# An embedding tower on one core: layers of the next-to-last blocks in other places, one set of loads on another queue, and stores of 27 partitions in place of 32

## The chip, the core and the metric

The kernel runs on one core of a Trainium2 chip. The metric is the device time of one execution in microseconds (us). Engines are named as the profile names them: PE (matrix multiplication, with PEld for its weight loads), DVE, ACT and POOL (vector, scalar and general engines), and SP, which only issues DMAs. SP, ACT and POOL each have a DMA queue of their own: in the profile q1 is SP's, q10 ACT's, q0 POOL's, and q8 carries PE's instructions.

## The reference

For each of 2048 samples 27 rows of 128 numbers are looked up in 27 tables, all pairs of them are multiplied (351 dot products), 16 dense numbers are added, and three layers follow.

```
e = jnp.stack([tbl_0[ids[:, 0]], ..., tbl_26[ids[:, 26]]], axis=1)   # 2048 x 27 x 128
z = the 351 products e[n, i] . e[n, j] with i < j
h = jnp.concatenate([z, dense_ctx], axis=1)                          # 367
h = jnp.maximum(h @ W_top1 + b_top1, 0.0)                            # 512
h = jnp.maximum(h @ W_top2 + b_top2, 0.0)                            # 256
y = h @ W_top3
```

## The kernel before

**Blocks and units.** The batch is cut into 8 blocks of 256 samples (two tiles of 128), numbered 0 to 7; block 7 is called LAST. The dot products of a block are made in 8 units of 32 samples. Unit `u` of block `b` is `dot_unit(b, u)`: 32 small matmuls (64 in the profile, since each float32 matmul is there as two, each with its weight load), which ACT copies out of PSUM in `empty_dots`. While the dots of one block run, the embedding rows of the next tile are brought in.

**Embeddings.** Sixteen features come by gathers: POOL issues 264 indirect DMAs (line 391) back to back, in groups of four. PE transposes a group (`tile_group`, line 710), ACT copies it into `emb`. The last group belongs to the last tile of block 7 and is used from unit 4 of block 7 on. The other 11 features come by masks that DVE makes and PE multiplies with the tables (`onehot`); for the last block these end before its unit 0 does.

**From dots to layers.** The dots of a block lie in SBUF with four groups of samples on 32 partitions each, of which 27 hold data. `dots_store` writes them to `dots_dram`, one DMA for each group, and `z_loads` reads them back in the order that layer 1 wants, in four DMAs. For blocks 0 to 5 ACT issues these loads (`load_z`, at unit 1 of the next block); it first waits for the stores to land (`dots_out`). For block 6 POOL issues them after its last gather. DVE splits the loaded numbers into high and low parts (`split_z`), PE runs `layer1` (36 matmuls in four parts `m`), ACT and DVE make the hidden values, PE runs `layer2` (24 matmuls) and `layer3`.

**The last block.** Its dots are stored in two halves: units 0 to 3 by four stores of SP, and units 4 to 7 by two stores of SP and two of ACT. POOL loads the first half back (line 405), SP (line 367) and POOL (line 409) the second. In its units stand layers 2 and 3 of block 5 (`LATE_LAYER2_AT`, `LATE_LAYER3_AT`). After its unit 7 come all of layers 1 and 2 of block 6, then `last_layer1` (36 matmuls, in the order of the three parts `c` of the input, each behind its split on DVE), `layer3` of block 6, `last_layer2`, and `layer3` of block 7.

Each engine works through its own instructions in order; semaphores hold an instruction until others have got far enough.

Of the kernel before, what the change touches and what calls it, by code (L numbers as in the profile page):

```python
# [15 lines left out]
FEATURES = 27  # L16
# [10 lines left out]
BLK = 256  # L27
# [3 lines left out]
QUAD = 4  # L31
NQ = BLK // QUAD
PAD = P // QUAD
# [58 lines left out]
M1, M2 = H1 // P, H2 // P  # L92
# [16 lines left out]

SPLIT_Z_AT, LAYER1_AT, SPLIT_H1_AT, LAYER2_AT, LAYER3_AT = 3, (3, 4, 5, 6), (5, 7), 7, 0  # L110

LATE_LAYER2_AT, LATE_LAYER3_AT = 2, 3

LOAD_Z_AT = 1

# [10 lines left out]
def build(nc, ids_gather, ids_onehot, dense, tables, w1, b1, w2, b2, w3, y):  # L126
# [6 lines left out]
    with ExitStack() as ctx:  # L133
# [73 lines left out]
        dots_out = [sem(f"dots_out{k}") for k in range(2)]  # L207
# [8 lines left out]
        z_split = sem("z_split")  # L216
# [15 lines left out]
        def dots_store(b, at, src, ng, s):  # L232

            dst = bass.AP(dots_dram.tensor, b * P * FEATURES * NQ + at + s * ng,
                          [[FEATURES * QUAD * ng, PAD], [QUAD * ng, FEATURES], [1, ng]])
            return dst, src[PAD * s:PAD * (s + 1), :].rearrange("p (j g) -> p j g", g=ng)

        def z_loads(b, at, cols, ng):

# [31 lines left out]
        def _(sp):  # L272
# [61 lines left out]
            for b in range(BLOCKS):  # L334
# [16 lines left out]
                if b + 2 < BLOCKS:  # L351
                    for f in range(IDB_RING):
                        load_idb(b + 2, f)

            for q in range(TILES):
                sp.wait_ge(dots_ps_empty, UNITS * LAST + UNITS_TILE * (q + 1))

                store_dots(LAST, q * P * LAST_HALF, dots[:, LAST % 2, q * LAST_HALF:(q + 1) * LAST_HALF],
                           NQ // TILES, last_out[q], range(QUAD) if q == 0 else range(QUAD // 2))
                if q == 0:  # L360
                    store_y(LAST - 2)
# [11 lines left out]
        @block.gpsimd  # L373
        def _(pool):
            nc.gpsimd.iota(cmp_i[:, :], pattern=[[1, CHUNKS]], base=0, channel_multiplier=CHUNKS
                           ).then_inc(cmp_iota, 1)
            nc.gpsimd.memset(ident[:, :], 0.0).then_inc(ident_zeroed, 1)
            pool.wait_ge(ident_zeroed, 1)
            nc.gpsimd.affine_select(out=ident[:, :], in_=ident[:, :], compare_op=ALU.not_equal, fill=1.0,
                                    base=0, pattern=[[-1, P]], channel_multiplier=1).then_inc(ident_ready, 1)  # L380
            pool.wait_ge(ident_ready, 1)
            pool.wait_ge(idx_in, 16)
            for t in range(NT):
                for g in range(groups(t)):
                    n = group(t, g)
                    if n >= RING:

                        pool.wait_ge(tile_ps_full, n - RING + 1)
                    for i in range(GROUP):
                        feature, at = SLOTS[group_slot(g) + i], GROUP * n + i  # L390
                        nc.gpsimd.indirect_dma_start(  # L391
                            rows[:, n % RING, i, :], None, tables[feature][:, :],
                            bass.IndirectOffsetOnAxis(idx[:, at:at + 1], 0)
                            ).then_inc(gathered[n % RING], 16)

            pool.wait_ge(z_split, 3 * (LAST - 1))
            pool.wait_ge(dots_out[(LAST - 1) % 2], 16 * QUAD * ((LAST - 1) // 2 + 1))
            for c, dst, src in z_loads(LAST - 1, 0, slice(0, BLK), NQ):
                nc.gpsimd.dma_start(dst, src).then_inc(late_z_in[c], 16)

            pool.wait_ge(z_split, 3 * LAST)
            nc.gpsimd.dma_start(*dense_load(LAST)).then_inc(late_dense_in, 16)
            pool.wait_ge(last_out[0], 16 * QUAD)
            for c, dst, src in z_loads_tile(0):
                nc.gpsimd.dma_start(dst, src).then_inc(late_z_in[c], 16)
            pool.wait_ge(last_out[TILES - 1], 16 * QUAD)
            for c, dst, src in z_loads_tile(TILES - 1):
                if c == 2:
                    nc.gpsimd.dma_start(dst, src).then_inc(last_z_in[c], 16)
# [150 lines left out]
        def _(dve):  # L560
# [38 lines left out]
            def split_z(b, c):  # L599
                if c == 0:  # L600
                    dve.wait_ge(dense_in, 16 * (b + 1))
                if b < LAST - 1:
                    dve.wait_ge(z_in[c], (32 if c == 2 else 16) * (b + 1))
                else:
                    dve.wait_ge(late_z_in[c], 32 if c == 2 else 16)
                nc.vector.tensor_copy(z_hi[0:K_ROWS[c], c, :], zT[0:K_ROWS[c], c, :]
                                      ).then_inc(z_hi_ready, 1)
                dve.wait_ge(z_hi_ready, 3 * b + c + 1)
                nc.vector.tensor_tensor(z_lo[0:K_ROWS[c], c, :], zT[0:K_ROWS[c], c, :],
                                        z_hi[0:K_ROWS[c], c, :].bitcast(f32), ALU.subtract  # L610
                                        ).then_inc(z_split, 1)

            def split_z_tile(q, c):
                if q == 0:
                    if c == 0:
                        dve.wait_ge(late_dense_in, 16)
                    dve.wait_ge(late_z_in[c], (32 if c == 2 else 16) * 2)
                else:
                    dve.wait_ge(last_z_in[c], 32 if c == 2 else 16)
                k, cols = K_ROWS[c], slice(q * P, (q + 1) * P)  # L620
                nc.vector.tensor_copy(z_hi[0:k, c, cols], zT[0:k, c, cols]).then_inc(z_hi_ready, 1)
                dve.wait_ge(z_hi_ready, 3 * (LAST + q) + c + 1)
                nc.vector.tensor_tensor(z_lo[0:k, c, cols], zT[0:k, c, cols], z_hi[0:k, c, cols].bitcast(f32),
                                        ALU.subtract).then_inc(z_split, 1)
# [58 lines left out]
        def _(pe):  # L683
# [134 lines left out]
            for b in range(BLOCKS):  # L818
                for u in range(UNITS):
                    t = TILES * b + u // UNITS_TILE + 1  # L820
                    for g in GROUPS_AT[u % UNITS_TILE]:
                        if t < NT and g < groups(t):
                            tile_group(t, g)
                    dot_unit(b, u)
                    if b < LAST:
                        for f, h in unit_parts(u):
                            onehot(b + 1, f, h)
                    if 1 < b < LAST and u == LAYER3_AT:
                        layer3(b - 2)
                    if b == LAST and u == LATE_LAYER2_AT:  # L830
                        layer2(b - 2)
                    if b == LAST and u == LATE_LAYER3_AT:
                        layer3(b - 2)
                    if 0 < b < LAST:
                        if u in LAYER1_AT:
                            layer1(b - 1, LAYER1_AT.index(u))
                        if u == LAYER2_AT and b < LAST - 1:
                            layer2(b - 1)

            for m in range(M1):  # L840
                layer1(LAST - 1, m)
            layer2(LAST - 1)
            last_layer1()
# [63 lines left out]
```

## Time and profile before

| what | before |
|---|---|
| time, median of 3 runs (lowest, highest) | 370.87 us (370.37, 372.69) |
| the profiled execution: its time, its span | 370.21 us, 368.2 us |
| PE busy / matmuls | 325.4 us (88%) / 6312 |
| POOL busy (264 gathers) | 260.5 us (71%) |
| DVE busy, ACT busy | 251.3 us (68%), 133.3 us (36%) |
| DMA | 46.38 MB in 58753 packets |

The profile shows one execution. Times in its rows are counted from the start of its span. A matmul's bar is longer than the distance to the next one, as matmuls overlap; the distance is what counts. Engines that wait show no bar.

### The profile page before, as it was taken

What the parts mean: (1) busy time and instruction counts of PE and PEld (TensorE: products, weight loads), DVE (VectorE), ACT (ScalarE), POOL (GpSimd) and SP (SyncE); (2) the same over time, 40 slices, a digit from 0 to 9 for tenths busy, and PEclk for the clock granted to TensorE, in tenths of its full rate; (3) what the DMA queues carried; (4) which work ended last, traced back from release to release, by engine and by line L of the source; (5) the groups of instructions that cost most, each with busy time, mean ns of one, the idle gap of its engine ahead of it and who ended that gap; (6) DMA issues with size and microseconds to landing.
All of it is one profiled execution on the core that took longest, in us unless ns stands there. A gap on an engine that the chain in (4) does not pass through costs nothing.

```text
span 368.2 us, 14389 instructions
## 1 busy us (share of the span) xinstructions
PE 325.4 (88%) x6312; PEld 300.7 (82%) x6312; DVE 251.3 (68%) x766; ACT 133.3 (36%) x236; POOL 260.5 (71%) x282
## 2 busy tenths in 40 slices
PE   0776778877899998999999999999999999976696
PEld 0765677776799988998999989999999999966695
DVE  3899579596867679665876689666876778720242
ACT  2454433532323532343433433333233343342322
POOL 5777777777777777777777777777777777777210
PEclk9999699999999999999999999999999999998999
DMA  6989955339534674338533664447534754263430
GB/s 171 243 214 233 212 155 103 75 85 190 142 83 93 134 159 118 81 85 190 141 83 95 147 160 101 95 101 166 138 82 95 183 135 98 72 132 103 71 72 0
DMA packets 58753, 46.38 MB, mean 126 GB/s; under 512 B 38652, under 2 KB 52587, under 8 KB 58692
## 3 DMA queue, kind: packets, MB, share of 16 engines
q1 hardware_dynamic: 45602, 25.17, 29.4%
q0 software_dynamic: 8912, 17.94, 21.1%
q10 hardware_dynamic: 4178, 2.38, 2.3%
q8 instruction: 49, 0.80, 0.9%
q14 instruction: 12, 0.10, 0.1%
HBM read 38.37 MB, written 7.09 MB: 123 GB/s over the span
## 4 chain that ended last, share of the span: by engine, by line
POOL 55%; PE 22%; issue 19%; DMA 3%; DVE 0%; ACT 0%; POOLq 0%
POOL rows L391 55%; PE onehot_ps L698 4%; PE onehot_ps L700 4%; PE dots_ps L726 4%; DMA rows<-tbl,idx 2%; PE mlp_ps L732 2%; PE mlp_ps L733 2%; PE mlp_ps L734 2%; PE tile_ps L710 2%; DMA idx<-ids_gather 1%; PE mlp_ps L781 0%; PE tile_ps L732 0%; PE onehot_ps L733 0%; PE onehot_ps L732 0%; PE tile_ps L734 0%
## 5 line engine op out<-in xcount | busy, mean ns | idle before, releaser
L391 POOL DMA_INDIRECT rows<-tbl,idx x264 | 253.3, 959 | 82.5 <-issue 79.9
L570 DVE TENSOR_SCALAR mask<-idb,cmp 125x256 fp32r<-125x256 int32 x672 | 209.0, 381 | 45.2 <-PE onehot_ps L700 35.3
L698 PE MATMUL onehot_ps<-mask,tab_hi 125*128 125x256 f32 x672 | 173.3, 297 | 20.4 <-DVE mask L570 10.3
L700 PE MATMUL onehot_ps<-mask,tab_lo 125*128 125x256 f32 x672 | 164.1, 282 | 0.0
L698 PEld LDWEIGHTS onehot_ps<-mask,tab_hi 125*128 125x128 f32 x672 | 128.2, 191 | 27.1 <-DVE mask L570 12.7
L700 PEld LDWEIGHTS onehot_ps<-mask,tab_lo 125*128 125x128 f32 x672 | 128.7, 192 | 0.0
L430 ACT COPY emb<-tile_ps 128x512 f32<-128x512 f32 x66 | 44.3, 671 | 60.4 <-PE tile_ps L710 53.9
L726 PEld LDWEIGHTS dots_ps<-emb 128*27 128x27 f32 x4096 | 46.3, 105 | 16.6 <-issue 13.7
L726 PE MATMUL dots_ps<-emb 128*27 128x27 f32 x4096 | 56.0, 194 | 3.5 <-issue 2.4
L421 ACT COPY emb<-onehot_ps 128x512 f32<-128x512 f32 (+1 forms) x46 | 36.5, 794 | 52.4 <-PE onehot_ps L700 52.4
L710 PE MATMUL tile_ps<-ident,rows 128*128 128x128 f32 x264 | 41.2, 279 | 13.7 <-DMA rows<-tbl,idx 13.6
L710 PEld LDWEIGHTS tile_ps<-ident,rows 128*128 128x128 f32 x264 | 30.4, 143 | 16.8 <-issue 16.6
L629 DVE SCALAR_TENSOR_TENSOR h_lo<-mlp_ps,h_hi 128x512 fp32r<-128x512 f32 x14 | 9.7, 692 | 38.0 <-ACT h_hi L465 38.0
L449 ACT COPY dots<-dots_ps 128x216 f32<-128x216 f32 x64 | 21.8, 340 | 22.0 <-PE dots_ps L726 21.6
L732 PE MATMUL mlp_ps<-z_hi,w_hi 125*128 125x256 f32 (+1 forms) x84 | 23.8, 283 | 1.4 <-issue 1.4
L465 ACT ACTIVATE h_hi<-mlp_ps 128x512 fp32r<-128x512 f32 x14 | 8.4, 597 | 42.5 <-PE mlp_ps L734 42.5
L734 PE MATMUL mlp_ps<-z_lo,w_hi 125*128 125x256 f32 (+1 forms) x84 | 23.7, 282 | 0.0
L733 PE MATMUL mlp_ps<-z_hi,w_lo 125*128 125x256 f32 (+1 forms) x84 | 23.6, 281 | 0.0
L732 PE MATMUL mlp_ps<-h_hi,w_hi 128*128 128x256 f32 x64 | 18.5, 290 | 0.7 <-DVE h_lo L629 0.7
L415 ACT CAST tab_hi<-emb 125x1024 fp32r<-125x1024 f32 x11 | 11.5, 1046 | 20.3 <-DMA emb<-tbl 20.3
L733 PE MATMUL mlp_ps<-h_hi,w_lo 128*128 128x256 f32 x64 | 18.2, 284 | 0.0
L734 PE MATMUL mlp_ps<-h_lo,w_hi 128*128 128x256 f32 x64 | 18.1, 283 | 0.0
(60 smaller groups left out, 170.4 us busy)
## 6 DMA issues: line engine op xcount, KB each, us to landing
idb<-ids_onehot SPq DMA_DIRECT2D x84, 128.0 KB
dots_dram<-dots SPq DMA_DIRECT2D x28, 216.0 KB
emb<-tbl SPq DMA_DIRECT2D x11, 448.0 KB
rows<-tbl,idx POOLq DMA_INDIRECT x264
zT<-dots_dram ACTq DMA_DIRECT2D x12, 117.0 KB
dots_dram<-dots SPq DMA_DIRECT2D x6, 108.0 KB, 3.2
zT<-dots_dram ACTq DMA_DIRECT2D x6, 104.0 KB
emb<-tbl SPq DMA_DIRECT2D x11, 52.0 KB
```

What stands on the lines that cost most here:

```text
L391: nc.gpsimd.indirect_dma_start(rows[:, n % RING, i, :], None, tables[feature][:, :], bass.IndirectOffsetOnAxis(idx[:, at:at + 1], 0)).then ...
L421: nc.scalar.copy(samples[b % 2][:, :, NG + a:NG + z], onehot_ps[:, pair(b, v) % 2, 0:(z - a) * BLK].rearrange("p (k b) -> p b k", k=z - a) ...
L430: nc.scalar.copy(samples[b % 2][:, q * P:(q + 1) * P, at:at + GROUP], tile_ps[:, n % 2, :].rearrange("p (k b) -> p b k", k=GROUP)).then_in ...
L449: nc.scalar.copy(dst[:, :, at:at + UNIT_Q], dots_ps[:, u % 2, 0:UNIT_Q * FEATURES].rearrange("p (c j) -> p j c", c=UNIT_Q)).then_inc(dots_ ...
L570: made = nc.vector.tensor_scalar(mask[0:VP, n % MASK_RING, c, :], idb[0:VP, k % IDB_RING, :], cmp[0:VP, at:at + 1], None, ALU.is_equal)
L698: nc.tensor.matmul(out, tab_hi[0:VP, f, at, :], mask[0:VP, k % MASK_RING, c, :], start=(at == 0), stop=False)
L700: done = nc.tensor.matmul(out, tab_lo[0:VP, f, at, :], mask[0:VP, k % MASK_RING, c, :], start=False, stop=(at == CHUNKS - 1))
L710: done = nc.tensor.transpose(tile_ps[:, n % 2, i * P:(i + 1) * P], rows[:, n % RING, i, :], ident[:, :])
L726: done = nc.tensor.matmul(dots_ps[PAD * s:PAD * s + FEATURES, u % 2, i * FEATURES:(i + 1) * FEATURES], sample, sample, start=True, stop=True)
L732: nc.tensor.matmul(out, w_hi, x_hi, start=first, stop=False)
L733: nc.tensor.matmul(out, w_lo, x_hi, start=False, stop=False)
L734: return nc.tensor.matmul(out, w_hi, x_lo, start=False, stop=last)
```

## The change

Four things are changed. Layers 2 and 3 of block 5 stand one unit earlier in block 7 (after units 1 and 2 in place of 2 and 3). The first half of layer 1 of block 6 (`m` 0 and 1, 18 matmuls) stands after unit 5 of block 7 in place of after unit 7. SP issues the four loads of block 6's inputs, behind its own stores of that block, and POOL no longer does. Every store of dots sends 27 partitions of a group in place of all 32.

```
-LATE_LAYER2_AT, LATE_LAYER3_AT = 2, 3
+LATE_LAYER2_AT, LATE_LAYER3_AT = 1, 2
+
+LATE_LAYER1_AT = 5
...
             dst = bass.AP(dots_dram.tensor, b * P * FEATURES * NQ + at + s * ng,
-                          [[FEATURES * QUAD * ng, PAD], [QUAD * ng, FEATURES], [1, ng]])
-            return dst, src[PAD * s:PAD * (s + 1), :].rearrange("p (j g) -> p j g", g=ng)
+                          [[FEATURES * QUAD * ng, FEATURES], [QUAD * ng, FEATURES], [1, ng]])
+            return dst, src[PAD * s:PAD * s + FEATURES, :].rearrange("p (j g) -> p j g", g=ng)
...
+            sp.wait_ge(dots_out[(LAST - 1) % 2], 16 * QUAD * ((LAST - 1) // 2 + 1))
+            for c, dst, src in z_loads(LAST - 1, 0, slice(0, BLK), NQ):
+                sp.dma_start(dst, src).then_inc(z_in[c], 16)
+
             for q in range(TILES):
                 sp.wait_ge(dots_ps_empty, UNITS * LAST + UNITS_TILE * (q + 1))
...
-            pool.wait_ge(z_split, 3 * (LAST - 1))
-            pool.wait_ge(dots_out[(LAST - 1) % 2], 16 * QUAD * ((LAST - 1) // 2 + 1))
-            for c, dst, src in z_loads(LAST - 1, 0, slice(0, BLK), NQ):
-                nc.gpsimd.dma_start(dst, src).then_inc(late_z_in[c], 16)
...
-                if b < LAST - 1:
-                    dve.wait_ge(z_in[c], (32 if c == 2 else 16) * (b + 1))
-                else:
-                    dve.wait_ge(late_z_in[c], 32 if c == 2 else 16)
+                dve.wait_ge(z_in[c], (32 if c == 2 else 16) * (b + 1))
...
+                    if b == LAST and u == LATE_LAYER1_AT:
+                        for m in range(M1 // 2):
+                            layer1(b - 1, m)
...
-            for m in range(M1):
+            for m in range(M1 // 2, M1):
                 layer1(LAST - 1, m)
```

On PE the first place is the middle of block 7, from the end of block 5's layer 2 to the start of block 6's layer 1. A row `dots_ps` with x32 is one unit, `tile_ps` x4 is one group of transposes, `h_hi` and `h_lo` rows are layer 2, `z_hi` and `z_lo` rows layer 1, `w_sb` layer 3. Before:

```order
L732 MATMUL mlp_ps<-h_hi,w_hi 128x256
L733 MATMUL mlp_ps<-h_hi,w_lo 128x256
L734 MATMUL mlp_ps<-h_lo,w_hi 128x256
L710 MATMUL tile_ps<-ident,rows 128x128 x4
L726 MATMUL dots_ps<-emb 27x27 x32
L781 MATMUL mlp_ps<-h,w_sb 1x64 x8
L726 MATMUL dots_ps<-emb 27x27 x128
L732 MATMUL mlp_ps<-z_hi,w_hi 128x256
```

The same place of the changed kernel, from the end of layer 2 of block 5 to the start of layer 1 of block 6:

```order
L732 MATMUL mlp_ps<-h_lo,w_hi 128x256
L708 MATMUL tile_ps<-ident,rows 128x128 x4
L724 MATMUL dots_ps<-emb 27x27 x32
L779 MATMUL mlp_ps<-h,w_sb 1x64 x8
L708 MATMUL tile_ps<-ident,rows 128x128 x4
L724 MATMUL dots_ps<-emb 27x27 x96
L730 MATMUL mlp_ps<-z_hi,w_hi 128x256
```

Layer 2 and layer 3 stand ahead of the last group of transposes, where before layer 2 stood ahead of it and layer 3 behind it, and three units (x96) follow that group before layer 1 begins, in place of unit 3, layer 3 and four more units. The other end of the inserted half of layer 1 is the last triple of its 18 matmuls, units 6 and 7, and the first triple of the second half:

```order
L730 MATMUL mlp_ps<-z_hi,w_hi 128x256
L731 MATMUL mlp_ps<-z_hi,w_lo 128x256
L732 MATMUL mlp_ps<-z_lo,w_hi 128x256
L724 MATMUL dots_ps<-emb 27x27 x64
L730 MATMUL mlp_ps<-z_hi,w_hi 128x256
L731 MATMUL mlp_ps<-z_hi,w_lo 128x256
L732 MATMUL mlp_ps<-z_lo,w_hi 128x256
```

The number of PE's instructions ahead of unit 4 of block 7 is the same in both; between unit 5 and unit 6 there are 18 matmuls more.

On SP the place is the end of its program, from the stores of block 6 on. Before:

```order
L312 DMA dots_dram<-dots 864x1x64 x4
L308 DMA zT<-dense 8x2x256
L312 DMA dots_dram<-dots 864x1x32 x4
L317 DMA y<-h 4x64
L312 DMA dots_dram<-dots 864x1x32 x2
L367 DMA zT<-dots_dram 117x1x128 x2
```

And in the changed kernel:

```order
L314 DMA dots_dram<-dots 729x1x64 x4
L310 DMA zT<-dense 8x2x256
L359 DMA zT<-dots_dram 117x1x256 x2
L359 DMA zT<-dots_dram 104x1x256
L359 DMA zT<-dots_dram 13x256
L314 DMA dots_dram<-dots 729x1x32 x4
L319 DMA y<-h 4x64
L314 DMA dots_dram<-dots 729x1x32 x2
L373 DMA zT<-dots_dram 117x1x128 x2
```

Four loads stand between the dense load of block 6 and the first stores of block 7, and each store has 729 runs (27 x 27) in place of 864 (32 x 27).

## Rows read from the trace of the kernel before

**Rows 1.** Waits, POOL: line waited for: us in total, times, longest.

```profile
POOL rows L391 <- issue: 79.9, 262, 0.3
POOL rows L391 <- PE tile_ps L710: 0.3, 1, 0.3
```

**Rows 2.** Timeline, POOL, end of its gathers: start, us, instruction, idle before.

```profile
331.37 0.94 POOL L391 DMA_INDIRECT rows<-tbl,idx  x1 [0.30 <-issue]
...
336.37 0.94 POOL L391 DMA_INDIRECT rows<-tbl,idx  x1 [0.30 <-issue]
337.32 2.40 POOL L399 DMA_DIRECT2D zT<-dots_dram  x4
```

**Rows 3.** Timeline, PE, block 7 and what follows.

```profile
334.93 1.09 PE L710 MATMUL tile_ps<-ident,rows 128*128 128x128 f32 x4 [3.06 <-DMA rows<-tbl,idx]
...
340.49 0.60 PE L710 MATMUL tile_ps<-ident,rows 128*128 128x128 f32 x4
...
341.97 1.53 PE L726 MATMUL dots_ps<-emb 128*27 128x27 f32 x138
345.36 1.48 PE L726 MATMUL dots_ps<-emb 128*27 128x27 f32 x118 [1.86 <-issue]
...
349.48 0.28 PE L732 MATMUL mlp_ps<-z_hi,w_hi 125*128 125x256 f32 x1 [1.37 <-issue]
...
356.52 0.28 PE L732 MATMUL tile_ps<-z_hi,w_hi 125*128 125x256 f32 x1
```

**Rows 4.** Windows: stretch, length, busy us and count by engine, PEclk, DMA share, GB/s.

```profile
331.87:334.93 3.06, 0.00 (x1) 0.03 (x1) 0.00 (x0) 0.34 (x1) 2.34 (x3) 1.00 0.35 87
334.93:338.34 3.41, 3.41 (x74) 3.02 (x75) 0.00 (x0) 1.02 (x2) 2.91 (x4) 0.50 0.24 61
345.36:349.48 4.12, 2.75 (x127) 2.60 (x128) 0.00 (x0) 0.68 (x2) 1.48 (x3) 1.00 0.49 78
349.48:352.72 3.24, 3.24 (x28) 3.24 (x27) 0.69 (x1) 0.60 (x1) 0.82 (x2) 1.00 0.88 164
...
343.39:346.80 3.41, 1.55 (x131) 1.38 (x119) 0.00 (x0) 0.68 (x2) 0.17 (x1) 1.00 0.86 135
348.53:352.25 3.72, 2.77 (x24) 2.77 (x24) 0.69 (x1) 0.60 (x1) 1.77 (x4) 1.00 0.96 170
```

**Rows 5.** DMA by queue, 342.95:343.10, then 347.15:347.30: packets, MB, share of 16 engines.

```profile
q8 instruction: 1, 0.02, 38.3%
...
q8 instruction: 1, 0.02, 39.9%
```

**Rows 6.** DMA by queue: whole page, then 348.2:356, then 343.35:346.85.

```profile
q10 hardware_dynamic: 4178, 2.38, 2.3%
...
q10 hardware_dynamic: 1760, 0.22, 19.2%
...
q1 hardware_dynamic: 3528, 0.44, 81.7%
```

**Rows 7.** Timeline, SP: stores of units 0 to 3, load of the second half.

```profile
342.17 2.92 SPq L312 DMA_DIRECT2D dots_dram<-dots  x4
...
352.84 1.75 SPq L367 DMA_DIRECT2D zT<-dots_dram  x2
```

**Rows 8.** Timeline, ACT: copy of unit 7, its two stores.

```profile
346.93 0.34 ACT L449 COPY dots<-dots_ps 128x216 f32<-128x216 f32 x1 [0.33 <-PE dots_ps L726]
347.30 1.55 ACTq L547 DMA_DIRECT2D dots_dram<-dots  x2
```

**Rows 9.** Timeline, DVE: first split of block 6, first split of the second half.

```profile
340.58 0.29 DVE L606 CAST z_hi<-zT 125x256 fp32r<-125x256 f32 x1 [14.14 <-DMA zT<-dots_dram]
...
355.80 0.29 DVE L623 TENSOR_TENSOR z_lo<-zT,z_hi 125x128 fp32r<-125x128 f32 x1
```

**Rows 10.** Timeline of one earlier block: SP's second pair of stores, ACT's loads.

```profile
288.96 2.03 SPq L312 DMA_DIRECT2D dots_dram<-dots  x2
...
297.33 3.75 ACTq L461 DMA_DIRECT2D zT<-dots_dram  x4
```

More of the change, by code:

```diff
@@ L616, in split_z_tile @@
                         dve.wait_ge(late_dense_in, 16)
-                    dve.wait_ge(late_z_in[c], (32 if c == 2 else 16) * 2)
+                    dve.wait_ge(late_z_in[c], 32 if c == 2 else 16)
                 else:
```

## The prediction

> **What bounds the kernel now.** I read the waits of POOL first, then the timeline of the end by engine, and then the DMA queues. POOL issues its 264 gathers without a break: 262 times it stood 0.3 us in "issue" and once for PE [rows 1]. So up to the last gather, which ends at 337.31 (336.37 + 0.94), POOL sets the pace, and no edit here touches it: the loads taken from POOL stood behind its last gather [rows 2]. What can move is the tail of 31 us from there to the end of the span at 368.2.
>
> In the tail the reader is to see three things. First, PE idles 3.06 us until 334.93 for the next-to-last group of rows, and then runs block 5's layer 2 until 340.49, when the last group has been waiting [rows 3]. Second, two waits that name no other engine: PE stops 1.86 us inside unit 6 and 1.37 us inside block 6's layer 1 [rows 3]. Between their ends it ran 127 matmuls and 128 weight loads [rows 4]. Third, the chain behind the last dots: ACT's copy of unit 7 begins at 346.93, the stores go out at 347.30, SP can load back at 352.84, DVE has split the first part at 356.09 (355.80 + 0.29) [rows 7 to 9]. That is 9.16 us. PE starts `last_layer1` at 356.52, right behind layer 2 of block 6 [rows 3]: both chains meet there, and what delays either delays the end.
>
> **Layers 2 and 3 of block 5, earlier.** Layer 2 (24 matmuls at 0.12 us, from 27 in 3.24 us [rows 4]: 2.9 us) moves into the idle stretch 331.87 to 334.93 [rows 4]; unit 2 and layer 3 then end near 336.9. The last group arrives 2.6 us after its last gather if it does as the group before (332.31 to 334.93 [rows 2, 3]): at 339.9 at the latest, 339.2 if the DMAs are quieter; I take 339.5. PE can start there 1.0 us sooner than at 340.49. But it now idles 2.6 us before it. The idle 3.06 us before 334.93 was followed by 3.41 us at a granted clock of 0.50, the lower level of 1.2 GHz [rows 4]; so half or all of the 1.0 us may be lost again. From the last transposes to the run of units 4 on took 1.5 us [rows 3]; unit 4 begins at 341.0 at the full clock, 342.0 at the half one. I take 341.1.
>
> **The first half of layer 1, after unit 5.** 18 matmuls, 2.2 us, go ahead of units 6 and 7, and 2.2 us less stand behind unit 7. Its input is ready if SP's loads land by then (below). What decides is the code. The count of PE's instructions ahead of unit 4 is unchanged, so a piece is still entered 10 into unit 4; 127 matmuls on, the next boundary falls after 9 or 10 of layer 1's 18, and 127 on from there about 10 matmuls before the end of unit 7. Before, these two fell into unit 6 and into layer 1 behind the dots. So the last of the dots now need one piece of code more than before. First piece: 341.1 + 0.1 + 3.2 = 344.4, where PE would be at 343.6 (two units of 0.65 and 9 x 0.12). Second piece: 3.2 us if nothing stands in its way (347.6), 4.1 as it was with stores in flight (348.5), and if its packet starts only 0.35 us after the last store packet, as it did (346.80 to 347.15 [rows 4, 5]), with stores that last longer (below) up to 351.0. I take 349.0. ACT's copy of unit 7 then begins at 349.1 in place of 346.93: **+2.2 us**, bounds 347.7 and 351.1.
>
> **Stores of 27 partitions.** The runs fall from 864 to 729, which looks like 16% less. But a DMA ends with as many completion packets as it is spread over engines, and q10 shows how many: two stores made 1760 packets, that is 2 x (864 + 16); the other 2418 of its 4178 come from six blocks of loads, 403 each, that is 117 + 117 + 104 + 13 runs and 4 x 13 [rows 6]. 16 divides 864; 13 is the largest number up to 16 that divides 117, 104 and 13. For 729 that number is 9. So each store should go to 9 engines: 81 runs on each in place of 54. If all four take the same nine, an engine gets 4 x 82 = 328 packets in place of 220. A packet took 13.0 ns (81.7% of 16 x 3.5 us over 3528 [rows 6]), and with gaps 15.5 ns (3.41 us over 220 [rows 4]): 4.3 to 5.1 us in place of 3.4. For the second half, 3.72 us [rows 4] becomes 4.3 to 5.5 us (16.9 ns with the gaps): +0.6 to +1.8 us on the chain behind unit 7. I take the middle, **+1.2 us**: 10.4 us in place of 9.16.
>
> What the rows don't show is whether these are the same nine. The Trainium skill (DMA: Bandwidth & Descriptors, section on why a DMA increments its semaphore by 16) says that a DMA uses the largest number of engines up to 16 that divides the slowest dimension of both sides, and from SP or ACT always the lowest-numbered ones; by that rule it is the sum above. If the four stores spread over all engines, 4 x 738 packets over 16 would take 0.84 of 3.72 us, and the chain falls to 8.6 us: that is the second rival.
>
> **The half clock.** Behind unit 7 PE has 18 matmuls, the wait for ACT (whose two stores, 1.55 us of issue [rows 8], stand ahead of its hidden values) and layer 2: done about 6.3 us after the copy began, at 355.4. The first split is done at 349.1 + 10.4 = 359.5. That idle stretch of 4 us is longer than the 3.06 us that was followed by 3.41 us at half clock, which costs at most 1.7 us of 36 matmuls. Bounds 0 and 1.7; I take **1.4 us**, near the row.
>
> **The four loads on SP.** They wait for the stores of block 6, behind which they stand on SP, and behind them stand the stores of block 7, due at 342.17 [rows 7]. Issue takes about 0.85 us each (1.75 us for two [rows 7]). Even if the stores of block 6 land as late as 336, the loads are out by 339.5 and split by 342, before layer 1 needs them at 342.5; DVE had them from 340.58 on before [rows 9]. Price: nothing, hidden under units 2 to 5; if that cover is gone, up to 1 us.
>
> **Earlier blocks.** ACT's loads at 297.33 come 6.3 us after SP's last store was issued (288.96 + 2.03) [rows 10]; with 9 engines the stores land 1 to 2.5 us later, ACT stands still so much longer in each of six blocks, and masks' inputs queue behind the stores. PE may fall behind by some us in all; the first 2.6 us of it go into its idle time before the last group. I put nothing for it, and 3 us as the upper bound.
>
> **Sum.** `last_layer1` starts at 359.5 in place of 356.52, +3.0, and the clock +1.4: 4.4 us. On the profiled execution's 370.21 us that gives 374.6; this lies 0.66 below the median of 370.87, on which it would be 375.3. I say 375.0. Its own range: 347.7 + 9.8 = 357.5 and no half clock gives +1.0 (371.2); 351.1 + 11.0 = 362.1 and 1.7 give +7.3 (377.5).
>
> **The rivals.**
> 1. *Not slower: the code is no longer late and the stores use all engines.* 18 matmuls between units 5 and 6 give the code 2.2 us more time, which speaks for it. Unit 7 ends at 341.1 + 1.3 + 2.2 + 1.3 = 345.9, the chain of 8.6 us ends at 354.6, 1.9 us sooner; half a us of clock comes off: 370.87 - 1.4 = 369.5. It decides when both pieces take less than about 2.5 us; the two seen took 3.2 and 4.1.
> 2. *Stores on all engines, code late.* 349.0 + 8.6 = 357.6, +1.1, clock 1.2: 373.2. Against it: the counts of completions.
> 3. *Nine engines, code not late.* 346.0 + 10.4 = 356.4, -0.1, clock 1.4: 372.2. The Trainium skill (Runtime: NRT & Kernel Launch, section Instruction fetch mechanics) says that code is fetched a page of 256 instructions ahead and that crossing a boundary is mostly hidden; by that rule it is this case. Against it: the two waits of 1.86 and 1.37 us.
> 4. *Earlier blocks fall behind.* The main case and up to 3 us more: 378.
>
> **Chances.** Main case 0.48; rivals 1 to 4: 0.09, 0.13, 0.10, 0.20. The range 371.5 to 378.3 leaves out rival 1 and the ends, 2 in 10. A change within 1% (3.7 us) is about what can't be told from none. Beyond it lie rival 4 and two thirds of the main case: slower 0.51; faster by over 1% needs more than rival 1 gives: 0.02; within 1%: 0.47.
>
> **What the next profile would show.** Right: PE's wait that names no engine inside the inserted half of layer 1 and another just before the end of unit 7; ACT's copy of unit 7 near 349; 738 packets for each store on q10 (1476 in place of 1760) and stores that hold a smaller DMA share for longer; over 10 us from that copy to the first split; a granted clock of 0.50 in part of `last_layer1`. Wrong: unit 7 done before 347, or 745 packets to a store, or a gather of POOL that waits for PE.

## The result, and the profile after

The changed kernel takes 373.42 us in the median of 13 runs (372.00 to 374.93); the kernel before, beside it, 371.81 (369.79 to 373.08, 13 runs). The ratio is 1.0049, 95% interval 1.0032 to 1.0067: 1.6 to 1.8 us slower. That is little, but no change at all lies outside the interval. The profiled execution has a span of 370.2 us, before 368.2.

POOL is what it was; the row that answers [rows 1] is

```profile
POOL rows L397 <- issue: 79.9, 262, 0.3
```

so the pace up to the last gather did not move. Everything that follows is in the tail. PE's timeline, the rows that answer [rows 3] (start, us, instruction, idle before it and what ended that):

```profile
339.61 0.63 PE L708 MATMUL tile_ps<-ident,rows 128*128 128x128 f32 x4 [2.27 <-DMA rows<-tbl,idx]
340.17 2.60 PE L724 MATMUL dots_ps<-emb 128*27 128x27 f32 x192
342.70 0.58 PE L730 MATMUL mlp_ps<-z_hi,w_hi 125*128 125x256 f32 x1
...
344.39 0.28 PE L730 MATMUL mlp_ps<-z_hi,w_hi 125*128 125x256 f32 x1
...
345.56 1.47 PE L724 MATMUL dots_ps<-emb 128*27 128x27 f32 x119
348.12 0.26 PE L724 MATMUL dots_ps<-emb 128*27 128x27 f32 x9 [1.09 <-issue]
...
352.52 0.38 PE L730 MATMUL mlp_ps<-h_hi,w_hi 128*128 128x256 f32 x1 [1.81 <-DVE h_lo L627]
...
358.47 0.35 PE L730 MATMUL tile_ps<-z_hi,w_hi 125*128 125x256 f32 x1 [1.57 <-DVE z_lo L621]
```

The last group is transposed from 339.61 on (340.49 before): layers 2 and 3 of block 5 no longer stand in front of it. Then come units 3 to 5, the inserted half of layer 1 at 342.70, units 6 and 7 at 345.56, and nine dots short of the end of unit 7 a stop of 1.09 us that names no engine. `last_layer1` starts at 358.47, 1.95 us later than before, and behind a wait for DVE, where before it stood right behind layer 2: only one of the two chains that met there decides now.

The other end of that chain, in the timelines of ACT, SP and DVE (answering [rows 7 to 9]):

```profile
348.44 0.34 ACT L450 COPY dots<-dots_ps 128x216 f32<-128x216 f32 x1 [1.52 <-PE dots_ps L724]
348.81 2.29 ACTq L548 DMA_DIRECT2D dots_dram<-dots  x2
...
341.53 3.48 SPq L314 DMA_DIRECT2D dots_dram<-dots  x4
...
355.16 1.64 SPq L373 DMA_DIRECT2D zT<-dots_dram  x2
...
358.03 0.29 DVE L621 TENSOR_TENSOR z_lo<-zT,z_hi 125x128 fp32r<-125x128 f32 x1
```

Unit 7 is copied at 348.44 in place of 346.93 (+1.51), and from there to the end of the first split (358.32) it is 9.88 us in place of 9.16 (+0.72). Less the 0.43 us that PE started behind the split before (356.52 - 356.09), more the 0.15 us now, that is the 1.95.

The queue that carries the last four stores, over their stretch (349.5 to 356; packets, MB, share of 16 engines; answers [rows 6]):

```profile
q10 hardware_dynamic: 1476, 0.19, 21.8%
```

1476 is 2 x (729 + 9): nine completions for each store, nine engines. And windows of the tail (stretch, length, busy us and count by engine, PEclk, DMA share, GB/s; [rows 4]):

```profile
341.00:345.00 4.00, 4.00 (x153) 3.90 (x144) 0.00 (x0) 1.02 (x3) 0.42 (x1) 0.67 0.36 60
353.00:356.00 3.00, 3.00 (x20) 3.00 (x19) 1.35 (x7) 0.48 (x1) 0.35 (x1) 0.65 0.30 34
358.00:361.00 3.00, 2.53 (x21) 2.56 (x22) 1.24 (x5) 0.00 (x0) 0.00 (x0) 1.00 0.01 3
361.00:365.00 4.00, 4.00 (x45) 3.64 (x45) 1.50 (x4) 1.68 (x5) 0.00 (x0) 1.00 0.00 0
```

The lower level of the clock (1.2 GHz) falls on units 3 to 5 and the first matmuls of the inserted half of layer 1 (to 343.7), and on layer 2 of block 6. Layer 2 has cover, since PE waits 1.57 us for DVE behind it; the first stretch I read as covered by a piece of code that PE could not have before 344.39 (below). `last_layer1` runs at the upper level.

### The profile page after: what moved, and what is told of

It is laid out like the page before. It is cut to its first block, busy times and chain, and to the rows that moved or that the text cites. A ratio compares the mean times of both kernels' runs of the same rounds, so it can differ in the third digit from the quotient of the medians.

```text
span 370.2 us, 14388 instructions
## 1 busy us (share of the span) xinstructions
PE 328.5 (89%) x6312; PEld 303.5 (82%) x6312; DVE 250.7 (68%) x766; ACT 133.2 (36%) x236; POOL 257.8 (70%) x278
## 4 chain that ended last, share of the span: by engine, by line
POOL 67%; issue 22%; DMA 5%; PE 5%; DVE 0%; ACTq 0%; ACT 0%; SPq 0%; POOLq 0%
POOL rows L397 67%; DMA rows<-tbl,idx 2%; DMA dots_dram<-dots 1%; PE dots_ps L724 1%; DMA zT<-dots_dram 1%; PE mlp_ps L730 1%; DMA idx<-ids_gather 1%; PE mlp_ps L731 0%; PE mlp_ps L732 0%; PE tile_ps L708 0%; PE tile_ps L730 0%; ACTq L548 0%; PE onehot_ps L731 0%; PE tile_ps L732 0%; PE onehot_ps L730 0%
## 5 line engine op out<-in xcount | busy, mean ns | idle before, releaser
L696 PE MATMUL onehot_ps<-mask,tab_hi 125*128 125x256 f32 x672 | 175.5, 299 | 17.3 <-DVE tab_lo L578 9.6
L698 PE MATMUL onehot_ps<-mask,tab_lo 125*128 125x256 f32 x672 | 166.3, 285 | 0.0
L696 PEld LDWEIGHTS onehot_ps<-mask,tab_hi 125*128 125x128 f32 x672 | 130.1, 194 | 23.1 <-issue 10.5
L698 PEld LDWEIGHTS onehot_ps<-mask,tab_lo 125*128 125x128 f32 x672 | 130.4, 194 | 0.0
L724 PE MATMUL dots_ps<-emb 128*27 128x27 f32 x4096 | 55.1, 194 | 1.9 <-issue 1.1
L708 PE MATMUL tile_ps<-ident,rows 128*128 128x128 f32 x264 | 40.4, 275 | 15.8 <-DMA rows<-tbl,idx 15.7
```

What stands on the lines that cost most here:

```text
L696: nc.tensor.matmul(out, tab_hi[0:VP, f, at, :], mask[0:VP, k % MASK_RING, c, :], start=(at == 0), stop=False)
L698: done = nc.tensor.matmul(out, tab_lo[0:VP, f, at, :], mask[0:VP, k % MASK_RING, c, :], start=False, stop=(at == CHUNKS - 1))
L708: done = nc.tensor.transpose(tile_ps[:, n % 2, i * P:(i + 1) * P], rows[:, n % RING, i, :], ident[:, :])
L724: done = nc.tensor.matmul(dots_ps[PAD * s:PAD * s + FEATURES, u % 2, i * FEATURES:(i + 1) * FEATURES], sample, sample, start=True, stop=True)
```

## The experiments

Each kernel was timed in five rounds beside the kernel before, in three groups (e, f and g), so a ratio between kernels of two groups carries the error of both. One table holds them all; the stretches are those of the one profiled execution of each kernel, which need not be a typical one: from the last transposes to ACT's copy of unit 7, from there to the start of `last_layer1`, from there to the end of the span. (Some expectations count from unit 4's first matmul, 1.4 to 1.9 us behind the last transposes. They say TensorE, ScalarE and SyncE for PE, ACT and SP.)

| kernel | layer 1 ahead of unit 6 | stores | ratio to before | to copy 7 | to `last_layer1` | to the end |
|---|---|---|---|---|---|---|
| before | none | 32 | 1 | 6.44 | 9.59 | 11.68 |
| after | 18 matmuls | 27 | 1.0049 (1.0032 to 1.0067) | 8.83 | 10.03 | 11.73 |
| e1_store32 | 18 | 32 | 1.0071 (1.0038 to 1.0104) | 10.40 | 8.68 | 13.25 |
| f4_two_28 | 18 | 28 | 1.0079 (1.0054 to 1.0105) | 9.10 | 9.55 | 11.74 |
| e3_one_part | 9 | 27 | 1.0002 (0.9973 to 1.0031) | 6.94 | 10.07 | 11.76 |
| e4_one_part_store32 | 9 | 32 | 0.9997 (0.9968 to 1.0025) | 7.40 | 10.69 | 11.73 |
| f2_no_move | none | 27 | 0.9972 (0.9945 to 0.9999) | 6.65 | 10.05 | 11.74 |
| f3_no_move32 | none | 32 | 0.9999 (0.9971 to 1.0026) | 7.12 | 9.48 | 11.70 |
| f1_before27 | none | 27 | 0.9973 (0.9941 to 1.0006) | 6.83 | 9.87 | 11.78 |
| g1_border_no_move | none, border shifted | 27 | 1.0018 (0.9993 to 1.0042) | 8.61 | 10.71 | 11.74 |
| g4_one_part_border | 9, border shifted | 27 | 1.0053 (1.0024 to 1.0081) | 9.60 | 9.71 | 11.80 |
| e2_shifted_code | 18, border shifted | 27 | 1.0044 (1.0010 to 1.0079) | 7.45 | 10.02 | 13.22 |
| g2_two_shifted | 18, border shifted | 27 | 1.0054 (1.0028 to 1.0080) | 7.42 | 11.49 | 14.42 |
| g3_shift_256 | none, shift of a whole piece | 27 | 0.9993 (0.9961 to 1.0024) | 6.77 | 11.38 | 13.27 |

### Less of layer 1 moved

e3_one_part moves one part, f2_no_move none:

```diff
-                        for m in range(M1 // 2):
+                        for m in range(1):
...
-            for m in range(M1 // 2, M1):
+            for m in range(1, M1):
```

```diff
-                    if b == LAST and u == LATE_LAYER1_AT:
-                        for m in range(M1 // 2):
-                            layer1(b - 1, m)
...
-            for m in range(M1 // 2, M1):
+            for m in range(M1):
```

> The changed kernel with one part m of layer 1 (9 matmuls, 18 instructions) behind unit 5 in place of two. The border between pieces of code then falls two instructions behind unit 7. Theory (code): the only wait for code is at the start of unit 6; ACT's copy of unit 7 begins at about 346.5 in place of 348.4 and the 9 matmuls more behind it (1.1 us) lie under the chain of stores and loads: ratio to the kernel before about 1.001. Rival (what counts is the 18 matmuls' own time ahead of the dots): copy 1.1 us sooner, ratio 1.002. Rival (nothing of that is on the path): 1.005.

> The changed kernel with layer 1 of block 6 wholly behind unit 7 again, as before; layers 2 and 3 of block 5 one unit earlier, SyncE's loads and the stores of 27 stay. Theory 'the border costs': the end of the second piece falls behind unit 7 again, unit 4's first matmul to the copy of unit 7 is 5.0 to 5.6 us in place of 7.4; ratio to before 0.997 to 1.002, that is 1 to 2 us faster than the changed kernel, and much like the kernel with one part moved (1.000). Rival 'SyncE's loads or the earlier layers 2 and 3 are the loss': the ratio stays near 1.005 and unit 7's copy is at 348 or later.

With nothing moved the changed kernel is 0.77% faster than with both parts (1.0049 / 0.9972; 0.45 to 1.1%), 2.9 us. SP's loads and the earlier layers 2 and 3, which it keeps, are not the loss. In the profiled executions 2.2 us lie in the way to the copy of unit 7, 6.65 us in place of 8.83. PE's timeline of f2_no_move, then of e3_one_part:

```profile
343.88 1.66 PE L724 MATMUL dots_ps<-emb 128*27 128x27 f32 x118 [1.41 <-issue]
...
355.86 0.36 PE L730 MATMUL tile_ps<-z_hi,w_hi 125*128 125x256 f32 x1 [0.94 <-DVE z_lo L621]
```

```profile
344.22 1.56 PE L724 MATMUL dots_ps<-emb 128*27 128x27 f32 x128
347.68 0.28 PE L730 MATMUL mlp_ps<-z_hi,w_hi 125*128 125x256 f32 x1 [1.90 <-issue]
```

f2_no_move has one wait for code in the dots, where the kernel before had it, 118 dots from the end. In e3_one_part the 9 matmuls stand in that wait's place (units 6 and 7 run through), and the next wait, of 1.90 us, comes at the first matmul behind unit 7, under the stores. That matmul's weight load still ran at 345.71, so the border sits 1 instruction behind the dots there. In the changed kernel 9 matmuls and 8 weight loads, 17 instructions, come behind it: the second part's 18 instructions are the difference.

### The border moved, the work left in place

Small matmuls at PE's start move the ends of all pieces forward in the work, four instructions for each (two matmuls and two weight loads). They run almost wholly in idle time, since PE's first other work begins at 9.5 to 10.5 us; only the 64 of g3_shift_256 last longer, and that work begins at 11.29 there.

```diff
+            for _ in range(N):
+                nc.tensor.matmul(mlp_ps[0:1, 0, 0:64], ident[:, 0:1], ident[:, 0:64], start=True, stop=True)
```

The number N is 58 in e2_shifted_code and 55 in g2_two_shifted (both on the changed kernel), 9 in g1_border_no_move and 64 in g3_shift_256 (on f2_no_move), 5 in g4_one_part_border (on e3_one_part).

> The kernel of f2_no_move (no layer 1 ahead of unit 6, stores of 27) with 9 small fp32 matmuls, 36 instructions whose result is unused, at the start of TensorE's program. They move every end of an instruction piece 36 instructions forward in the work, so that one falls some 16 ahead of the end of unit 7, as in the changed kernel, with nothing else of the change. Theory 'where the border falls decides': a wait for instructions shows inside unit 7, the copy of unit 7 comes 1 to 3 us later than in f2_no_move (unit 4's first matmul to that copy 6.5 to 8 us in place of 5.2), ratio to before 1.002 to 1.007. Rival 'the moved matmuls themselves cost': as f2_no_move, 5.2 us and 0.996 to 1.000.

> The kernel of e3_one_part (one part of layer 1 ahead of unit 6) with 5 small fp32 matmuls (20 instructions, result unused) at the start, which move the border from 2 instructions behind the end of unit 7 to some 18 ahead of it. Theory 'where the border falls decides': unit 4's first matmul to the copy of unit 7 goes from 5.5 to 6.5 to 8 us, ratio from 1.0002 to 1.003 to 1.007. Rival 'the moved matmuls themselves cost': the ratio stays at 0.998 to 1.002, half way between f2_no_move and the changed kernel.

PE's timeline of g1_border_no_move, then of g4_one_part_border:

```profile
345.52 1.79 PE L724 MATMUL dots_ps<-emb 128*27 128x27 f32 x128 [1.72 <-issue]
348.97 0.32 PE L724 MATMUL dots_ps<-emb 128*27 128x27 f32 x8 [1.67 <-issue]
```

```profile
345.59 0.55 PE L730 MATMUL mlp_ps<-z_hi,w_hi 125*128 125x256 f32 x1 [2.19 <-issue]
...
347.78 1.46 PE L724 MATMUL dots_ps<-emb 128*27 128x27 f32 x118
349.56 0.27 PE L724 MATMUL dots_ps<-emb 128*27 128x27 f32 x10 [0.32 <-issue]
```

Without any of layer 1 moved, the border alone brings the stop of 1.67 us eight dots before the end, and the way to the copy of unit 7 goes from 6.65 to 8.61 us; the time rises by 0.46% over f2_no_move (0.1 to 0.8%), to 1.0018, just under the 1.002 to 1.007 that the theory gave. With one part and the border shifted it is 0.51% (0.1 to 0.9%) over e3_one_part, though by another road: the first border now stands right ahead of layer 1's part, so the 9 matmuls run behind that wait instead of inside it. By these two ratios about 1.8 us hang on where the pieces end, with nothing more to do than the small matmuls at the start. Both compare kernels of different groups; against g3_shift_256 (below), which is of its own group, g1_border_no_move is slower by 0.25% only (-0.15 to 0.65%). The stops that come where the count puts them are firmer than the price of them.

> The changed kernel with 58 small float32 matmuls (232 instructions) added at PE's start, where it waits for the tables anyway; their result is not used. They shift the borders between pieces of code by 232 of about 256: 24 instructions later in the program, so one falls behind the end of unit 7 in place of 17 instructions ahead of it. Theory (code): no wait that names no engine inside unit 7, one of up to 1.5 us early in unit 6; ACT's copy of unit 7 begins about 1.1 us sooner (347.3 in place of 348.4); ratio to the kernel before about 1.002. Rival (unit 7 waits for something else, as the stores in flight): the wait stays ten records ahead of its end and the ratio stays at 1.005.

> The changed kernel with 55 small fp32 matmuls (220 instructions, result unused) at the start of TensorE's program, three fewer than in e2_shifted_code, so that the border falls some 19 instructions behind unit 7, as in f2_no_move, with both parts of layer 1 still ahead of unit 6. Theory 'where the border falls decides': no wait in unit 7, unit 4's first matmul to the copy of unit 7 5.5 to 5.9 us, ratio 0.997 to 1.001. Rival 'the moved matmuls themselves cost' (e2_shifted_code's 1.0044 speaks for it): ratio 1.003 to 1.007, like the changed kernel.

> Control: f2_no_move with 64 small fp32 matmuls (256 instructions, result unused), a whole piece, so that the borders fall where they fall without them. If the added matmuls cost nothing by themselves, the ratio is that of f2_no_move, 0.995 to 1.000, and unit 4's first matmul to the copy of unit 7 is 5.2 us; if they cost (a later start, another course of the clock), the ratio is 1.001 or more, and e2_shifted_code and g2_two_shifted are to be read against this run.

These two expectations of the theory failed. With the border behind unit 7, the way to the copy falls as told, to 7.4 us from 8.83, yet the times stay at 1.0044 and 1.0054. In the profiled executions time is lost at the end instead. PE's timeline and windows of g2_two_shifted, then the same place of e2_shifted_code:

```profile
346.44 1.30 PE L724 MATMUL dots_ps<-emb 128*27 128x27 f32 x128
...
359.28 0.55 PE L730 MATMUL tile_ps<-z_hi,w_hi 125*128 125x256 f32 x1 [4.58 <-DVE z_lo L621]
```

```profile
358.00:361.00 3.00, 1.72 (x8) 1.75 (x9) 1.47 (x6) 0.00 (x0) 0.00 (x0) 0.60 0.11 34
361.00:365.00 4.00, 4.00 (x21) 4.00 (x21) 0.00 (x0) 0.00 (x0) 0.00 (x0) 0.50 0.00 0
```

```profile
356.08 0.55 PE L730 MATMUL tile_ps<-z_hi,w_hi 125*128 125x256 f32 x1 [2.67 <-DVE z_lo L621]
```

In g2_two_shifted PE has run out of work behind unit 7, stands 4.58 us, and `last_layer1` then runs at the lower level of the clock: 14.42 us to the end in place of 11.7. e2_shifted_code waits 2.67 us there and takes 13.22. Neither execution is typical: that of g2_two_shifted is the slowest of its 12 (375.72 us, median 373.52), and that of e2_shifted_code, low clock and all, one of the fastest (371.38, median 373.71). So the low clock at the end does not account for the time of e2_shifted_code, and where a typical execution of these two loses it is not shown. Over the 14 profiled executions the last stretch took 11.7 to 11.8 us ten times and 13.2 to 14.4 four times; the four had stood 1.79 (e1_store32), 2.10 (g3_shift_256), 2.67 and 4.58 us ahead of it, the ten 1.57 us or less, but for one of 2.55 (g4_one_part_border).

The control is no clean one: g3_shift_256 is 0.2% over f2_no_move (-0.2 to 0.6%), but its PE starts later (11.29 us), and its profiled execution, too, has the low clock at the end and a longer way to `last_layer1` (11.38 us). So the added matmuls may cost something themselves, and a single profile cannot say how often. Against g3_shift_256, which has 64 of them for 55 and the border behind unit 7 too, g2_two_shifted is 0.6% slower (0.2 to 1.0%): moving two parts costs even where no border falls inside unit 7.

### The stores

e1_store32, e4_one_part_store32 and f3_no_move32 put 32 partitions back, as here; f4_two_28 takes 28, and f1_before27 gives the kernel before the 27 and nothing else.

```diff
-                          [[FEATURES * QUAD * ng, FEATURES], [QUAD * ng, FEATURES], [1, ng]])
-            return dst, src[PAD * s:PAD * s + FEATURES, :].rearrange("p (j g) -> p j g", g=ng)
+                          [[FEATURES * QUAD * ng, 32], [QUAD * ng, FEATURES], [1, ng]])
+            return dst, src[PAD * s:PAD * s + 32, :].rearrange("p (j g) -> p j g", g=ng)
```

> The changed kernel with one part undone: stores of 32 partitions again. Theory (nine engines and slower issue lengthen the chain behind unit 7): q10 goes back to 880 packets a store, the time from ACT's copy of unit 7 to the first split of the second half goes from 9.9 us back to about 9.2, SP's four stores from 3.48 us back to about 2.9 us of issue; the waits for code stay (one just before the end of unit 7). Time 0.7 to 1.0 us under the changed kernel: ratio to the kernel before about 1.0025. Rival (the code alone makes it slower): ratio stays at 1.005. Rival (the stores alone do): 1.000.

> The kernel before with nothing changed but the stores: 27 partitions of each dots tile in place of 32, so a store of half a tile lands on 9 DMA engines in place of 16. Theory 'the border costs, the stores do not': the order on TensorE is that of before, so unit 4's first matmul to ScalarE's copy of unit 7 stays at about 5.0 to 5.5 us; the chain from that copy to the first split of the last block grows from 9.2 to about 9.9; the instruction pieces come a little sooner, since less of the stores is in flight beside them; sum within 0.7 us of before, ratio 0.999 to 1.002. Rival 'nine engines are the loss': the chain grows by 0.7 to 1.2 and nothing comes back, ratio 1.002 to 1.004, and after is this loss plus little else.

> As e3_one_part, and stores of 32 partitions again. Theory: copy of unit 7 at about 346.3, chain of 9.2 us, first split of the second half done at 355.5 in place of 356.1 in the kernel before, and last_layer1 starts there: 0.7 to 1.1 us faster than before, ratio 0.997 to 0.998. Rival (the moved layers gain nothing since the half clock takes it back in units 3 to 5): 1.000.

> The kernel of f2_no_move with stores of 32 partitions, so that layers 2 and 3 of block 5 one unit earlier and SyncE's loads of block 6 are all that is left of the change. Theory 'these two cost nothing': ratio to before 0.998 to 1.001, copy of unit 7 to first split 9.2 us, as before. Beside f2_no_move it gives the price of the stores without a border in the way: 0 to 0.7 us in favour of 32 if the chain decides, 0.5 us or more in favour of 27 if the freed engines do. Rival 'SyncE's loads delay': the stall of SyncE's queue shows in block 6's split, later than 340.5, and the ratio is 1.003 or more.

Three of these expectations missed the time. e1_store32 lies above all that was named for it (1.0025, 1.005 or 1.000), f1_before27 below its 0.999 to 1.002, and e4_one_part_store32 did not gain what the theory gave it (0.997 to 0.998); f3_no_move32 came as told.

Four pairs differ in the stores alone. 27 against 32 gave -0.22% (changed kernel against e1_store32), -0.27% (f1_before27 against before), -0.27% (f2_no_move against f3_no_move32) and +0.05% (e3_one_part against e4_one_part_store32): -0.18% in the mean, 0.19% either way. So the stores of 27 are no part of the loss; f3_no_move32, which keeps SP's loads and the earlier layers 2 and 3, stands at 0.9999 and acquits these too, to within 0.3%.

The chain did become longer. In the two pairs without a moved layer 1 the stretch from the copy to `last_layer1` is 0.3 and 0.6 us longer with 27, and 1.35 us in the changed kernel against e1_store32 (in the fourth pair, e4_one_part_store32, PE came later than the chain). SP needs 1.60 us to issue the last two stores wherever they have 27 partitions, and 1.27 or 1.28 with 32 in three kernels, but 2.01 in e1_store32, so the count of partitions is not all of it (f2_no_move, f3_no_move32, e1_store32):

```profile
346.17 1.60 SPq L314 DMA_DIRECT2D dots_dram<-dots  x2
```

```profile
347.48 1.27 SPq L314 DMA_DIRECT2D dots_dram<-dots  x2
```

```profile
350.83 2.01 SPq L314 DMA_DIRECT2D dots_dram<-dots  x2
```

In three of the four pairs some of it comes back ahead of the copy (0.46, 0.47 and 1.57 us; f1_before27 needs 0.39 us more than the kernel before). The 1.57 are those of e1_store32; its PE timeline:

```profile
342.58 1.30 PE L724 MATMUL dots_ps<-emb 128*27 128x27 f32 x118 [0.79 <-issue]
...
346.69 0.28 PE L730 MATMUL mlp_ps<-z_hi,w_hi 125*128 125x256 f32 x1 [1.53 <-issue]
...
350.14 0.26 PE L724 MATMUL dots_ps<-emb 128*27 128x27 f32 x9 [1.08 <-issue]
```

Three stops, 3.40 us in all, where the changed kernel has one of 1.09. With 32 partitions the stores run on all 16 engines, and I read the row as stores that hold up the packet of code; but it bears this out for one stop at most. The first stop waits for a packet that began at 339.90 to 340.05, before SP issued the first of these stores (341.82), and PE had come there at the upper clock (1.00 from 338 to 341.8; the changed kernel 0.50 from 341 to 343). The piece behind it took 4.1 us (342.58 to 346.69), the next 3.5 us (to 350.14), less than the 3.7 of the changed kernel. What part of the 0.2% is due to the stores' hold on the code stays open.

> The changed kernel (two parts of layer 1 ahead of unit 6) with stores of 28 partitions in place of 27. If the number of engines follows from how evenly the runs divide (756 runs of a half tile, 54 each on 14 engines), the chain from the copy of unit 7 to the first split lies between that of 27 (9.9) and that of 32 (8.5 in the two-part kernel), and the wait for code between that of 27 (unit 4 to copy of unit 7 7.4 us) and that of 32 (8.9). If ScalarE's longer issue (0.85 us or more for one store with 27, 0.65 with 32) comes from the odd count of partitions, it is short again with 28; if from the division among engines, it stays long. Time 1.004 to 1.008 of before either way, since the border is where it was.

Stores of 28 send 1540 packets on q10 (350.5 to 357), 2 x (756 + 14): fourteen engines, as even division forecasts. They are no better than 27, the time 1.0079, within the 1.004 to 1.008 expected, and the issue is not shorter, 2.32 us for SP's last two stores. With the 2.01 us of e1_store32 beside it, this does not tell whether the count of partitions, the count of engines or something else sets the time of an issue.

```profile
q10 hardware_dynamic: 1540, 0.19, 19.4%
...
349.98 2.32 SPq L314 DMA_DIRECT2D dots_dram<-dots  x2
```

## Why the prediction was right, and where it was off

The main case happened, and the signs told for it with three exceptions: no stop showed inside the inserted half of layer 1, copy to first split took 9.88 us and not over 10, and `last_layer1` did not run at half clock. The median is 373.42 us where 375.0 was forecast, within the range of 371.5 to 378.3, and the change is slower but within 1%. The mechanism was right and the size was not: all three terms of the sum were too large, +4.4 us in all where 1.6 to 1.8 came. That the time fell well inside the range is in part luck. The range reaches below the 371.81 us that the kernel before took beside it, so a kernel that did not become slower at all would have been inside too, and the forecast started from 370.87, 0.9 us lower, which hides that much of the error.

- **The last group, 339.5, and unit 4, 341.1.** Measured 339.61 and 341.1. Layers 2 and 3 of block 5 fill the idle time, as told.
- **The code.** The count of instructions was right to a dot: the second stop came nine before the end of unit 7, for "about 10". The first stop, forecast inside layer 1's half, did not show: PE idled 2.27 us before the last group, ran at half clock until 343.7 (0.67 in the window 341 to 345), and reached the border just when the piece was there, at 344.39: its packet began at 342.15 to 342.30 and took 0.92 us, and 1.3 us behind that is 344.4. The second piece's packet begins in the window 345.45 to 345.60, long before the last stores (the first row is of the first packet):

```profile
q8 instruction: 1, 0.02, 38.3%
...
q8 instruction: 1, 0.02, 55.9%
```

55.9% of 16 engines for 0.15 us is 1.34 us, so it ends near 346.8, and PE goes on 1.3 us later, as in [rows 3, 5]. From 344.39 to 348.12 the piece took 3.7 us; I had allowed 4.6. The copy of unit 7 came at 348.44 for 349.1: +1.5 in place of **+2.2**.
- **The stores.** Nine engines and 1476 packets: right. The Trainium skill (DMA: Bandwidth & Descriptors, section on why a DMA increments its semaphore by 16) has the rule of the largest divisor. The 1476 and 1540 packets agree with it. The chain grew by 0.72 us for **+1.2**, near the lower bound. What the step missed is the other side: it priced only the chain behind unit 7, and not what stores on fewer engines leave free for the code ahead of it. By the four pairs this part as a whole is worth between nothing and -0.4%; the loss that I booked is in none of them.
- **The half clock.** **+1.4** on the path; in the profiled execution nothing: the low level fell on layer 2, which waits for DVE anyway. The mechanism is real, 1.5 to 2.7 us in four of the other executions, above all where two parts stand ahead of unit 6 (three of five). It is a term with a chance, and I booked it as a certain one.
- **SP's loads, nothing.** Issued at 334.16, split by 340.47 (DVE's last row of them, below), before layer 1 at 342.70.

```profile
340.04 0.43 DVE L607 TENSOR_TENSOR z_lo<-zT,z_hi 118x256 fp32r<-118x256 f32 x1
```

- **Rival 1 and 3** fall with the stop of 1.09 us, **rival 2** with the 1476 packets. The Trainium skill (Runtime: NRT & Kernel Launch, section Instruction fetch mechanics) calls the crossing of a code page mostly hidden. The stops here, 1.09 us in the changed kernel and up to 2.51 us in e4_one_part_store32, say otherwise where dots use up a piece in 1.4 us. **Rival 4** falls too: the last group came 0.9 us sooner, not later.

In the profiled execution the terms measured make +1.95 (copy +1.51, chain +0.72, and 0.28 less between split and `last_layer1`); the sum had +4.4. How the 2.9 us (0.77%) by which the changed kernel lies behind f2_no_move divide between the border and the moved matmuls stays open. In the profiled executions the way to the copy is 0.8 us longer with both parts moved and the border behind unit 7 (7.4 us in e2_shifted_code and g2_two_shifted for 6.65) and 1.4 us longer again with the border inside it (8.83). The times do not follow this: the border alone costs 0.46% (g1_border_no_move), one part alone 0.3% (-0.1 to 0.7%), and both parts with the border behind unit 7 cost 0.82% (g2_two_shifted, 0.4 to 1.2%), as much as the changed kernel with its border inside. So each seems to cost by itself, the prices do not add up, and no kernel here has both parts moved without the loss. The gap to before is smaller because f2_no_move is 0.28% under it; the stores of 27 may give that, by the four pairs.

Moving layer 1 could gain little here: behind unit 7 nearly all of it lies under the stores' way of 9 to 10 us. In the kernel before `last_layer1` started 0.43 us behind its split, and in f2_no_move it waits 0.94 us for it. The best kernel of these is f2_no_move, the change without that part: 370.32 us, 0.9972 of before (0.9945 to 0.9999), and 0.77% under the changed kernel. f1_before27, the kernel before with the new stores alone, stands beside it at 0.9973.

## What to carry to other kernels

Work that already lies under a DMA's way is not made cheaper by moving it ahead of what starts that DMA; here it lengthened the road to the start and left the engine idle behind it, in some executions at a low clock after that. When an engine is fed short instructions faster than its code arrives, count instructions to the ends of the pieces and see which one falls in front of the last thing that others wait for: 20 and 36 instructions at the start moved a stop to the dot that was counted here, and the time by about half a per cent. And a DMA that uses fewer engines is to be priced on both sides: its own way became longer here, and the kernel as a whole did not become slower.

## What the runs showed that I had not expected

- Shifting the code with no other change (g1_border_no_move) costs 0.46% over f2_no_move (0.1 to 0.8%), as much as the whole change did over the kernel before.
- The last layers take 11.7 us or 13.2 to 14.4, by the clock that PE is granted there, in executions of kernels that differ elsewhere only.
- One store of 27 partitions takes SP 0.80 us to issue, though it carries less than one of 32, which took 0.64 us in three kernels and 1.0 in e1_store32.
